# The gated stage in pairs of steps, with edge products in two row halves

### Which function is being tuned?

```python
src, dst = (edge_index[0], edge_index[1])
ei = jnp.concatenate([x[src], edge_attr], axis=-1)
core = jnp.maximum(ei @ W1 + b1, 0.0) @ W2 + b2
gate = jax.nn.sigmoid(ei @ Wg + bg)
msg = gate * core
agg = jax.ops.segment_sum(msg, dst, num_segments=x.shape[0])
```

### What does the change do?

The stage is written anew in rounds of two steps. The attributes of an even step go to partitions 0 to 63 and those of the odd step to 64 to 127 of one buffer; the edge weights are loaded twice, into both halves. The edge product of a step is now two matmuls of 64 rows and 256 columns, and those of the two steps alternate, each step writing its own PSUM bank. The transposes of both steps stand at the end of the round. Row buffers go from 4 to 8, the one-hot buffer from 2 to 4. The copies of indices by GpSimd go, here and in the attention stages.

```diff
+                act.dma_start(k["wee"][DE:, 0:D], a["W1"][D:D + DE, :]).then_inc(loaded, 16)
+                act.dma_start(k["wee"][DE:, D:], a["Wg"][D:D + DE, :]).then_inc(loaded, 16)
...
-    RING = 4
+    RING = 8
...
-                def body(i):
-                    if i.live:
-                        pe.wait_ge(ea_in[i.slot(RING)], i.turns(RING) * 16)
-                        if i.back(2).live:
-                            pe.wait_ge(z_made, i.back(2).done)
-                        nc.tensor.matmul(edge_ps[:, i.slot(2)], eat[:, i.slot(RING)], k["wee"][:],
-                                         start=True, stop=True).then_inc(edge_made, 1)
...
+                def edge_pair(s):
+                    for side in range(2):
+                        pe.wait_ge(ea_in[(s + side) % RING], (s // RING + 1) * 16)
+                    for c in range(2):
+                        cols = slice(c * D, (c + 1) * D)
+                        for side in range(2):
+                            rows = slice(side * DE, (side + 1) * DE)
+                            last = nc.tensor.matmul(edge_ps[:, side, cols], eat[rows, s % RING // 2], k["wee"][rows, cols],
+                                                    start=True, stop=True)
+                            if c == 1:
+                                last.then_inc(edge_made, 1)
...
+                for s in range(0, STEPS + 4, 2):
+                    if s < STEPS:
+                        edge_pair(s)
+                    if 2 <= s < STEPS + 2:
+                        core(s - 2)
+                    if 4 <= s:
+                        total(s - 3)
+                    if 2 <= s < STEPS + 2:
+                        core(s - 1)
+                        total(s - 2)
+                    if s < STEPS:
+                        turn(s)
+                        turn(s + 1)
...
+                for s in range(STEPS + 1):
+                    if s < STEPS:
+                        act.wait_ge(z_made, s + 1)
+                        nc.scalar.activation(gate[:, s % 4], z[:, s % 2, D:], ACT.Sigmoid).then_inc(gate_made, 1)
+                    if s % 2:
+                        for j in (s - 1, s):
+                            act.wait_ge(turned, j + 1)
+                            nc.scalar.activation(rt[:, j % 2], hid_ps[:, j % 2, 0:2 * P], ACT.Relu).then_inc(relu_made, 1)
...
+                for s in range(0, STEPS + 4, 2):
+                    if s >= 4:
+                        add(s - 4)
+                    if s < STEPS:
+                        make_z(s)
+                    if 2 <= s < STEPS + 2:
+                        message(s - 2)
+                    if s < STEPS:
+                        make_z(s + 1)
+                    if s >= 4:
+                        add(s - 3)
+                    if 2 <= s < STEPS + 2:
+                        message(s - 1)
...
-                        if i.k % IRING == 0:
-                            if i.back(2 * IRING).live:
-                                pool.wait_ge(leaky_made, i.back(IRING + 1).done)
-                            nc.gpsimd.tensor_copy(dl[:, half], k["dl"][:, bass.ds(i.s, IRING)])
-                            nc.gpsimd.tensor_copy(ix[:, half], k["idx"][:, bass.ds(i.s, IRING), :]).then_inc(ix_ready, 1)
-                            pool.wait_ge(ix_ready, i.turns(IRING))
-                            nc.gpsimd.nop(nofuse=True)
```

More of the change, by code:

```diff
@@ L334, in setup @@
         emean_made = sem("emean_made", scope)
-        padded = sem("padded", scope)
         eb_made = sem("eb_made", scope)
@@ L380, in _ @@
                 act.dma_start(k["acc"][:, :, 0:D], a["x"].rearrange("(t p) f -> p t f", p=P)).then_inc(loaded, 16)
-                act.wait_ge(padded, 1)
                 act.dma_start(k["wee"][0:DE, 0:D], a["W1"][D:D + DE, :]).then_inc(loaded, 16)
                 act.dma_start(k["wee"][0:DE, D:], a["Wg"][D:D + DE, :]).then_inc(loaded, 16)
+                act.dma_start(k["wee"][DE:, 0:D], a["W1"][D:D + DE, :]).then_inc(loaded, 16)
+                act.dma_start(k["wee"][DE:, D:], a["Wg"][D:D + DE, :]).then_inc(loaded, 16)
                 act.dma_start(k["w2"][:], a["W2"].rearrange("(c p) f -> p c f", p=P)).then_inc(loaded, 16)
@@ L403, in _ @@
                 act.wait_ge(table_out, 16 * (1 + SW * PARTS))
-                act.wait_ge(loaded, 16 * 8)
+                act.wait_ge(loaded, 16 * 10)
             @block.gpsimd
@@ L425, in _ @@
                     nc.gpsimd.indirect_dma_start(out=ewin[:, j], out_offset=None, in_=a["ea4"], in_offset=at).then_inc(win_in, 16)
-                pool.wait_ge(loaded, 16 * 8)
+                pool.wait_ge(loaded, 16 * 10)
                 for t in range(NT):
@@ L461, in _ @@
                 nc.vector.memset(k["tile_i"][:], 0).then_inc(zeroed, 1)
-                nc.vector.memset(k["wee"][:], 0.0).then_inc(padded, 1)
                 for c in w:
@@ L475, in _ @@
                     link(last)
-                dve.wait_ge(loaded, 16 * 8)
+                dve.wait_ge(loaded, 16 * 10)
                 nc.vector.tensor_reduce(easum[:], ea[:].rearrange("p c k -> p k c"), AX.X, ALU.add).then_inc(counted, 1)
@@ L559, in gated_steps @@
 def gated_steps(nc, a, k, sb, ps, sem):
-    RING = 4
+    RING = 8
     with ExitStack() as scope:
-        ix = sb("g_ix", [P, 2, IRING, 2], I32, scope)
-        dl = sb("g_dl", [P, 2, IRING], F32, scope)
         xw = sb("g_xw", [P, RING, 2 * D], F32, scope)
-        eat = sb("g_eat", [P, RING, P], F32, scope)
+        eat = sb("g_eat", [P, RING // 2, P], F32, scope)
         z = sb("g_z", [P, 2, 2 * D], F32, scope)
@@ L570, in gated_steps @@
         msg = sb("g_msg", [P, 2, D], F32, scope)
-        hot = sb("g_hot", [P, 2, P], F32, scope)
+        hot = sb("g_hot", [P, 4, P], F32, scope)
         edge_ps = ps("edge_ps", [P, 2, 512], scope)
@@ L575, in gated_steps @@
         sum_ps = ps("sum_ps", [P, 2, 512], scope)
-        ix_ready = sem("g_ix_ready", scope)
         xw_in = [sem(f"g_xw_in{i}", scope) for i in range(RING)]
@@ L588, in gated_steps @@
         added = sem("g_added", scope)
-        padded = sem("g_padded", scope)
         with nc.Block() as block:
@@ L594, in _ @@
                 rows = Numbers(sp, "g_row", k["row_i"], RMAX)
-                def body(i):
-                    if i.back(RING).live:
-                        sp.wait_ge(edge_made, i.back(RING).done)
+                for s in range(STEPS):
+                    half = s % 2 * DE
+                    if s >= RING:
+                        sp.wait_ge(edge_made, s - RING + 1)
                         nc.sync.nop(nofuse=True)
-                    sp.dma_start(eat[0:DE, i.slot(RING)], a["ea64t"][:, bass.ds(rows.of(i.s), P)]).then_inc(ea_in[i.slot(RING)], 16)
@@ L601, in _ @@
-                sp.wait_ge(padded, 1)
-                every_step(body, U, STEPS, 0)
+                    sp.dma_start(eat[half:half + DE, s % RING // 2], a["ea64t"][:, bass.ds(rows.of(s), P)]
+                                 ).then_inc(ea_in[s % RING], 16)
             @block.gpsimd
             def _(pool):
-                nc.gpsimd.memset(eat[:], 0.0).then_inc(padded, 1)
-                def body(i):
-                    half = i.k // IRING % 2
-                    if i.k % IRING == 0:
-                        if i.back(2 * IRING).live:
-                            pool.wait_ge(msg_made, i.back(IRING + 1).done)
-                        nc.gpsimd.tensor_copy(dl[:, half], k["dl"][:, bass.ds(i.s, IRING)])
-                        nc.gpsimd.tensor_copy(ix[:, half], k["idx"][:, bass.ds(i.s, IRING), :]).then_inc(ix_ready, 1)
-                        pool.wait_ge(ix_ready, i.turns(IRING))
-                        nc.gpsimd.nop(nofuse=True)
-                    if i.back(RING).live:
-                        pool.wait_ge(z_made, i.back(RING).done)
-                        nc.gpsimd.nop(nofuse=True)
-                    at = bass.IndirectOffsetOnAxis(ap=ix[:, half, i.k % IRING, 0:1], axis=0)
-                    nc.gpsimd.indirect_dma_start(out=xw[:, i.slot(RING)], out_offset=None, in_=k["d_xw"],
-                                                 in_offset=at).then_inc(xw_in[i.slot(RING)], 16)
@@ L623, in _ @@
-                every_step(body, U, STEPS, 0)
+                for s in range(STEPS):
+                    if s >= RING:
+                        pool.wait_ge(z_made, s - RING + 1)
+                        nc.gpsimd.nop(nofuse=True)
+                    at = bass.IndirectOffsetOnAxis(ap=k["idx"][:, s, 0:1], axis=0)
+                    nc.gpsimd.indirect_dma_start(out=xw[:, s % RING], out_offset=None, in_=k["d_xw"],
+                                                 in_offset=at).then_inc(xw_in[s % RING], 16)
@@ L657, in _ @@
-                every_step(body, U, STEPS, 3)
+                def edge_pair(s):
[9 more added lines that the diff above has]
+                                last.then_inc(edge_made, 1)
@@ new lines, in turn, with core @@
+                def turn(s):
+                    pe.wait_ge(z_made, s + 1)
```

(50 more changed lines are left out.)

### What did one profiled run look like?

How to read it: one execution, slowest core, us unless ns; L and a number is a source line. 1 busy time by engine, 2 the same in 40 slices (tenths; PEclk the granted TensorE clock), 3 DMA queues, 4 the chain that set the end, 5 groups by cost and what they waited for, 6 DMA issues and landing times. The chain is left out here.

```text
span 4166.7 us, 98438 instructions
## 1 busy us (share of the span) xinstructions
PE 3667.4 (88%) x27944; PEld 3104.6 (75%) x27944; DVE 3154.4 (76%) x10860; ACT 2040.7 (49%) x8592; POOL 1914.7 (46%) x2525
## 2 busy tenths in 40 slices
PE   5599999999958799999999999999746998999990
PEld 1366666666633699999999999999635888888880
DVE  4566666666677677777777777777776888888887
ACT  0133333333313566666666666666523555555550
POOL 0544444444433555555555555555246555555543
PEclk9799999999979999999999999999878999999995
DMA  5544444444422444444444454444300333333331
GB/s 192 141 124 116 124 116 123 117 122 118 121 52 110 140 139 141 140 140 140 140 141 140 141 141 140 140 140 140 79 18 30 105 105 105 104 107 104 106 95 35
DMA packets 242723, 486.49 MB, mean 117 GB/s; under 512 B 72622, under 2 KB 122634, under 8 KB 242224
## 3 DMA queue, kind: packets, MB, share of 16 engines
q0 software_dynamic: 120384, 383.36, 32.3%
q1 hardware_dynamic: 111110, 83.98, 6.9%
q10 hardware_dynamic: 10730, 13.14, 0.9%
HBM read 448.28 MB, written 32.04 MB: 115 GB/s over the span
## 5 line engine op out<-in xcount | busy, mean ns | idle before, releaser
L1170 POOL DMA_INDIRECT t_xl<-d_xl,t_ix x832 | 791.2, 951 | 1031.8 <-PE banks L1220 869.7
L1185 PE MATMUL banks<-t_leaky,att_col 128*128 128x128 f32 x4992 | 830.6, 289 | 0.0
L1220 PE MATMUL banks<-t_xl,t_exps_t 128*128 128x128 f32 (+1 forms) x4160 | 739.7, 309 | 94.8 <-ACT t_exps_t L1253 94.6
L1185 PEld LDWEIGHTS banks<-t_leaky,att_col 128*128 128x128 f32 x4992 | 722.2, 191 | 45.0
L1247 ACT ACTIVATE t_exps<-banks,t_low 128x128 f32<-128x128 f32 x2080 | 729.8, 366 | 0.2
L1239 ACT ACTIVATE t_slope<-banks 128x512 f32<-128x512 f32 (+1 forms) x832 | 410.0, 493 | 647.5 <-PE banks L1210 642.2
L1204 PE MATMUL banks<-ident,t_xl 128*128 128x128 f32 x2496 | 697.4, 279 | 28.9 <-DMA t_xr<-d_xr,t_ix 15.8
L1282 DVE SCALAR_TENSOR_TENSOR acc<-acc,t_fade,banks 128x128 f32 (+1 forms) x2080 | 662.0, 368 | 1.0 <-issue 0.3
L1309 DVE TENSOR_TENSOR t_leaky<-banks,t_slope 128x512 f32<-128x512 f32 (+1 forms) x832 | 463.1, 557 | 250.8 <-ACT t_slope L1239 249.5
L1220 PEld LDWEIGHTS banks<-t_xl,t_exps_t 128*128 128x128 f32 x4160 | 529.5, 192 | 122.7 <-ACT t_exps_t L1253 117.9
L682 DVE TENSOR_TENSOR g_z<-banks,g_xw 128x512 f32<-128x512 f32 x416 | 287.7, 692 | 348.5 <-PE banks L632 348.3
(11 more groups left out here) (191 smaller groups left out, 6716.8 us busy)
## 6 DMA issues: line engine op xcount, KB each, us to landing
t_dlb<-d_dl SPq DMA_DIRECT2D x104, 256.0 KB
g_eat<-in_ea64t SPq DMA_DIRECT2D x416, 32.0 KB, 2.2
t_xl<-d_xl,t_ix POOLq DMA_INDIRECT x832, 3.3
t_ea<-d_ea SPq DMA_DIRECT2D x208, 36.0 KB
d_xw<-s_xws SPq DMA_DIRECT2D x26, 256.0 KB
g_xw<-d_xw,g_ix POOLq DMA_INDIRECT x416
d_xl<-acc SPq DMA_DIRECT2D x26, 256.0 KB
d_xr<-p_xr SPq DMA_DIRECT2D x26, 256.0 KB
```

Source lines behind the costliest of these rows:

```text
L1170: nc.gpsimd.indirect_dma_start(out=rows[:, i.slot(RING)], out_offset=None, in_=k[f"d_x{side}{layer}"], in_offset=at).then_inc(landed[i.slo ...
L1185: nc.tensor.matmul(o, w["att_col"][:, c:c + 1].to_broadcast((P, P)), leaky[:, j.slot(4), c * P:(c + 1) * P], start=(c == h * ch // P), sto ...
L1220: last = nc.tensor.matmul(sum_ps[:, j.slot(2), cols], exps_t[:, j.slot(2), h * P:(h + 1) * P], xl[:, j.slot(RING), cols], start=True, stop ...
```

### What were the times without the change?

| | before |
|---|---|
| time, median of 3 | 4170.2 us (4169.53 to 4171.05) |
| the profiled execution | 4168.47 us, span 4166.7 us |
| TensorE matmuls busy | 3667.4 us (88% of the span) |
| VectorE busy | 3154.4 us (76%) |
| ScalarE busy | 2040.7 us (49%) |
| GpSimd busy | 1914.7 us (46%) |
| edge product of the gated stage, TensorE | 427.0 us in 832 instructions |
| VectorE's addition behind it | 287.7 us in 416 instructions |
| granted clock over the run | 0.958 |

### What happened to the run time?

Change in run time: -2.2%.

The changed kernel took 4078.13 us (median of 4, 4075.45 to 4080.03), beside 4170.62 us for the kernel before in the same comparison: a ratio of 0.9777, 95% interval 0.976 to 0.9794, a gain of 92.5 us.

A forecast was written before the change was run, and what follows sets the result against it. TensorE was taken to bound the gated stage: a pair of steps falls from 4.96 to about 4.46 us, 104 us over 208 pairs, plus perhaps 5 us from copies and rings, giving 4062 us, range 4005 to 4145 us.

The forecast's parts named there:

- TensorE as the limit: Gated stage: TensorE's matmuls start back to back, 2.48 us a step, 1032 us over 416 steps, busy 797.92 of 800 us.
- Five slots for eight passes: Edge products of two steps: eight half-width passes of about 0.215 us fit five slots, 1.07 us instead of 1.72.
- 0.15 us a pair for going from whole to half rows and back: TensorE in the gated stage: estimated extra cost of the row changes, 0.15 us a pair, which no row prices.
- 5 us for the copies and deeper buffers: All stages: GpSimd's copies and the deeper rings take little off the path, perhaps 5 us.
- The room of the others, and the schedule: Gated stage: VectorE's 3.26 us a pair still fits; both steps' relus, after late transposes, hide behind the next edge pair.
- The other side: Gated stage: halves run one after another, two switches a round drain some 0.25 us each, adding 104 us; slower had 0.09.

### Why was the prediction right, and where three of its terms were off?

**The cause.** The kernel became 92.5 us faster (4170.6 to 4078.1 us) because TensorE, the limit of the gated stage before and after, runs the edge products of two steps at the same time in its two row halves. Moving both steps onto the same half, and nothing else, brought 4260.4 us: 182.3 us, or 0.88 us a pair of steps (0.86 in the trace), is what the overlap gives. Going from whole to half rows and back in each of the 208 pairs takes 0.41 us of that away again. What is left is 0.45 us a pair, 93.6 us; the stage became 93.5 us shorter.

**TensorE as the limit.** The prediction took TensorE's distances from start to start as the time of a step, 2.48 us. They stayed the right currency: a pair of steps took 4.51 us instead of 4.96, the stage 943.6 us instead of 1037.1, and the rest of the kernel moved by about 2 us.

**Five slots for eight passes: wrong.** An fp32 matmul is two passes, and one pass of 256 columns takes a slot of 0.215 us. The prediction assumed that passes start in program order with both passes of a matmul on one half, so that the edge products of two steps need five slots, 1.07 us. They need four, 0.86 us: the changed kernel's trace has passes starting in twos, four times. Nor does the order count: with both matmuls of the even step ahead of those of the odd step the kernel took 4081.1 us, against 4078.1, and its stage 944.5 us, against 943.6. In that kernel a second pass started within 0.03 us of the first, although the four passes ahead of it on the other half take 0.86 us.

The Trainium skill, TensorE: Matmul & The Clock Gate, Part 3, says that matmuls on distinct row groups run concurrently; the trace agrees, with eight passes in four slots. The Trainium skill says in the same Part 3 that matmuls start and end in strict program order, without reordering. Here the measurement differs and decides: between the two halves that order does not hold.

**0.15 us a pair for going from whole to half rows and back: too small.** The prediction had this as a guess, and no row of the kernel before shows such a change. It cost 0.41 us: 0.11 us in the transposes ahead, 0.20 us inside the block of edge products (1.06 us for four slots of 0.215) and 0.10 us in the products with W2 behind. Around the block the weight loads show a part of it: the load for the first half-row pass starts with its matmul, where before the change it started 0.21 us ahead. The bias matmul put on half rows as well, which adds one such change and back a step, made the kernel 123.3 us slower, 0.30 us each time with bf16 weights.

The Trainium skill, TensorEngine Tiling (Array Packing), Key Properties, says that changing the tiling mode drains the engine. The gaps here, 0.41 us a pair, agree with that; how much of them is a drain and how much the late weight loads is not shown.

**The two errors cancel, by luck.** The prediction counted 1.07 + 0.15 = 1.22 us for the edge products of a pair with the changes of rows; they came to 0.86 + 0.41 = 1.27 us. One slot too many, 0.21 us, made up for most of the 0.26 us too little for the changes. So its gain of 0.50 us a pair was 0.45 by the trace, and the sum was near for partly wrong reasons.

**5 us for the copies and deeper buffers: nothing.** With the pair order, eight buffers and no copies, but whole-row edge products, the kernel took 4176.1 us, against 4170.9 for the kernel before, and its gated stage 1037.0 us, against 1037.1. GpSimd had been waiting for others before it copied (4.08 us idle before the copy at 900.96 us), and the attention stages, where the copies went too, took 2673.3 us before and 2672.8 after. This and the 0.05 us a pair, 10.5 us in the stage, are nearly all of the 16 us by which the forecast of 4062 us was too low.

**The room of the others, and the schedule.** VectorE at 1.59 us of 2.26 a step and the late transposes did not become a limit, as predicted: inside the stage TensorE was busy for 600 of 600 us by the modelled ends of its matmuls.

**The other side.** The case forecast for a slower kernel, no overlap and 0.5 us a pair for the changes of rows, gave 4274 us. The overlap did occur. The run in which it was taken away, with the real price of the changes, shows how near that case would have been: 4260.4 us.

### What carries over to other kernels?

Where a matmul contracts over 64 rows and TensorE is the limit, try two independent ones in different row halves, as here, where each also had its own PSUM bank: eight passes went in the slots of four. Count about 0.3 to 0.4 us for each trip from whole rows to half rows and back, so collect half-row work into one block; a block with the edge products of two steps saved 0.86 us and paid 0.4, and a lone bias matmul on half rows only paid. Take a stage's time from the distances between starts, and price a schedule without its main trick before crediting the schedule.

### What did the runs show of the hardware?

- Passes in different row halves don't keep the order of the program between them: with four passes of one step on one half queued first, those of the other step on the other half began within 0.03 us of the first, and the eight passes with their gaps took 1.07 us, as in alternating order (1.06 us). The last passes of both steps, fourth and eighth in the program, started together in all 208 pairs.
- On one half, eight passes over 64 rows and 256 columns took 1.92 us with the gaps: 0.86 us more than on two. Half the rows alone saved no time on a pass: 0.215 us, as a pass over 128 rows and 256 columns takes.
- The price of a change between whole and half rows shows on neighbours that did not change: transposes ahead of the half-row block went from 0.44 to 0.53 us, products behind it from 0.86 to 0.97 us. By their own busy time in the profile (0.60 us of the four transposes in both cases) it can't be seen, only from start to start.
- The weights of the first matmul behind such a change are not loaded ahead: the load started within 0.01 us of its matmul, where with whole rows the load for the edge product started 0.21 us ahead.
